# Two post-norm layers on one core: PSUM banks, the transposing of x, and the placing of a quantizer's work

**Profiler page.** The page is one execution under the profiler, slowest core; times in us unless marked ns, Lnnn a source line. Parts: engine busy times, 40 slices in busy tenths (PEclk is TensorE's granted clock), DMA queues, the critical chain, the costliest instruction groups (busy, mean ns, idle before and its releaser), DMA issues.

```text
span 905.0 us, 10964 instructions
## 1 busy us (share of the span) xinstructions
PE 862.5 (95%) x3984; PEld 409.3 (45%) x3984; DVE 581.1 (64%) x854; ACT 489.5 (54%) x614; POOL 380.3 (42%) x219
## 2 busy tenths in 40 slices
PE   7999999879999989999999999979899999999996
PEld 4556444334444434444455544424344444444442
DVE  1477968989989978998847767767721411321155
ACT  4778788657886778578624445777620322023110
POOL 0554546656576756485660103757520221022000
PEclk9999999999999999999999999989999999999998
DMA  9950812314132132411500000322110111000111
GB/s 346 416 243 1 318 31 57 69 36 104 43 88 56 64 91 67 114 33 38 129 1 1 1 1 15 65 56 56 33 32 1 24 24 47 0 1 1 47 49 45
DMA packets 83717, 64.29 MB, mean 71 GB/s; under 512 B 75216, under 2 KB 75984, under 8 KB 80848
## 3 DMA queue, kind: packets, MB, share of 16 engines
q1 hardware_dynamic: 83088, 62.56, 23.5%
q10 hardware_dynamic: 576, 1.05, 0.4%
HBM read 41.31 MB, written 4.19 MB: 50 GB/s over the span
## 4 chain that ended last, share of the span: by engine, by line
PE 62%; DVE 17%; issue 5%; ACT 5%; DVEq 5%; POOL 4%; DMA 1%; SPq 1%; ACTq 0%; POOLq 0%
PE bank L1027 13%; PE bank L1020 13%; PE bank L1110 13%; DVE big L1310 6%; PE bank L1084 5%; PE bank L903 5%; DVEq L1311 4%; PE bank L936 3%; DVE sring L1298 3%; PE bank L915 3%; PE bank L978 3%; PE bank L955 3%; POOL attn L568 2%; PE bank L947 1%; ACT x_nat L661 1%
## 5 line engine op out<-in xcount | busy, mean ns | idle before, releaser
L1027 PE MATMUL bank<-x_reg,big 128*128 128x512 f16 x1040 | 248.0, 386 | 13.5 <-ACT sring L723 13.5
L1020 PE MATMUL bank<-x_reg,big 128*128 128x512 f16 x1040 | 242.6, 380 | 9.4 <-DVE sring L1298 9.4
L1027 PEld LDWEIGHTS bank<-x_reg,big 128*128 128x128 fp8e4 (+1 forms) x1040 | 102.2, 99 | 142.3 <-ACT sring L723 19.5
L1298 DVE SCALAR_TENSOR_TENSOR sring<-bank,u_sc,sring 128x512 f32<-128x512 f32 x108 | 80.2, 742 | 133.0 <-PE bank L1027 100.9
L1020 PEld LDWEIGHTS bank<-x_reg,big 128*128 128x128 fp8e4 (+1 forms) x1040 | 101.3, 98 | 136.6 <-DVE sring L1298 11.1
L541 POOL TENSOR_TENSOR attn<-sring,attn 128x512 f16<-128x512 f32 x64 | 114.1, 1783 | 113.0 <-ACT attn L733 109.2
L1084 PE MATMUL bank<-big,attn 128*128 128x512 fp8e4 x512 | 121.0, 379 | 3.5 <-DVE x_reg L1386 3.1
L723 ACT ACTIVATE sring<-bank,g_sc 128x512 f32<-128x512 f32 x108 | 73.1, 677 | 89.5 <-PE bank L1020 89.4
L604 POOL TENSOR_TENSOR attn<-sring,attn 128x512 f16<-128x512 f32 x24 | 34.9, 1453 | 144.6 <-ACT attn L751 144.6
L1310 DVE TENSOR_TENSOR big<-big,attn 128x1408 f32<-128x1408 f32 x42 | 89.3, 2126 | 0.8
L568 POOL TENSOR_SCALAR attn<-big 128x1408 uint8<-128x1408 f32 x36 | 72.8, 2021 | 22.1 <-ACT attn L710 12.5
(11 more groups left out here) (144 smaller groups left out, 1051.9 us busy)
## 6 DMA issues: line engine op xcount, KB each, us to landing
big<-w_in SPq DMA_DIRECT2D x24, 704.0 KB, 4.4
big<-gate_T_in SPq DMA_DIRECT2D x4, 1024.0 KB, 11.9
big<-up_T_in SPq DMA_DIRECT2D x4, 1024.0 KB, 21.6
x_nat<-x_nat_in SPq DMA_DIRECT2D x4, 1024.0 KB, 21.9
big<-down_T_in SPq DMA_DIRECT2D x4, 1024.0 KB, 19.5
x_reg<-x_T_in SPq DMA_DIRECT2D x3, 1024.0 KB, 19.8
out<-x_nat SPq DMA_DIRECT2D x3, 1024.0 KB, 3.9
x_reg<-x_T_in ACTq DMA_DIRECT2D x4, 256.0 KB, 6.0
```

The lines of the kernel that those rows point to most:

```text
L1020: m = pe.matmul(gate_ps(n)[:, :], w, x, start=(i == 0), stop=(i == len(ops[0]) - 1))
L1027: m = pe.matmul(up_ps(n)[:, :], w, x, start=(i == 0), stop=(i == len(ops[1]) - 1))
L1298: STT(out=sring[:, n % 2, :], in0=up_ps(n)[:, :], scalar=sc, in1=sring[:, n % 2, :], op0=ALU.mult, op1=ALU.mult).then_inc(f.h, 1)
```

**Starting point.**

| | before |
|---|---|
| time of 3 runs | 908.28, 908.27, 906.72 us |
| profiled execution | 906.81 us, span 905.0 us |
| TensorE (PE) busy | 862.5 us, 95% |
| DVE busy | 581.1 us, 64% |
| ACT busy | 489.5 us, 54% |
| Pool busy | 380.3 us, 42% |
| matmul time in the chain that ended last | PE 62%, DVE 17% |
| mean granted TensorE clock | 0.99 |

**Reference program.**

```python
def attention(x, Wqkv, bqkv, Wo, bo):
    q, k, v = split(x @ Wqkv + bqkv)
    return softmax(q @ k.T / sqrt(128)) @ v @ Wo + bo

def bitlinear(x, w, scale):
    wq = sign(w) * (abs(w) > 0.7 * mean(abs(w)))
    return x @ (wq * scale).T

def nf4(w):
    flat = w.reshape(-1, 64)
    absmax = max(abs(flat), axis=1)
    idx = searchsorted(bounds, flat / absmax)     # 15 bounds
    return NF4_CODE[idx] * absmax

x = layernorm(x + attention(x, L0...))
x = layernorm(x + bitlinear(silu(bitlinear(x, gate)) * bitlinear(x, up), down))
x = layernorm(x + attention(x, L1...))
x = layernorm(x + (silu(x @ nf4(w1).T) * (x @ nf4(w2).T)) @ nf4(w3).T)
```

**Modification.** Gate and up rotate through all four banks of X, and each waits for the reader of the bank's contents of two tiles ago. The three batches of x that TensorE turned are split by ACT and DVE from x_nat and turned by DMA. Eight stripes are quantized in FFN 0, one in attention 1 (two steps for each batch) and three in FFN 1 as before. In FFN 0 ACT forms every whole number; in the stripes after it ACT forms those of odd steps and Pool those of even ones. The small maximum and scale matmuls that used the fourth bank go to banks of Y. The last output tile is computed in two halves of 256 columns, and the last layernorm has a shorter reciprocal square root. Normalizing batch 3 of x for FFN 1 moves from tile 8 to tiles 18 to 21, and some small maxima move by a few tiles.

```diff
-STRIPES0 = 9
-STRIPES1 = 12 - STRIPES0
-ONE_STEP = [n for n in range(3, N0) if n % NT0]
+STRIPES = {0: 8, 3: 1, 1: 3}
+BASE = {0: 0, 3: NQ * 8, 1: NQ * 9}
+LAST_STEP = 59
+ONE_STEP = [n for n in range(3, LAST_STEP + 1) if n % NT0]
+TWO_STEPS = [9, 12] + [NT0 * b + j for b in (1, 2) for j in (8, 10, 12)] + [NT0 * 3 + j for j in (8, 10)]
...
+ON_ACT = [m % NQ > 0 and (m < BASE[3] or m % NQ % 2 == 1) for m in range(NQ * 12)]
+ON_POOL = [m % NQ > 0 and not ON_ACT[m] for m in range(NQ * 12)]
...
-X_AT = [(0, 3, 1), (0, 9, 2), (0, 20, 3), (0, 27, 4), (0, 43, 5), (0, 58, 6), (1, 3, 9), (1, 8, 10), (1, 23, 11)]
+X_AT = [(2, 0, 0), (0, 3, 1), (0, 9, 2), (0, 20, 3), (0, 27, 4), (0, 43, 5), (0, 58, 6), (3, 0, 7), (3, TT, 8),
+        (1, 3, 9), (1, 8, 10), (1, 23, 11)]
...
         def gate_ps(n):
-            return X[(2 * n) % 3]
+            return X[(2 * n) % 4]
 
         def up_ps(n):
-            return X[(2 * n + 1) % 3]
+            return X[(2 * n + 1) % 4]
+
+        def last_ps(h):
+
+            return (Y[TT - 1], gate_ps(N1 - 1))[h][:, 0:256]
...
             def heights(steps):
                 for m in steps:
-                    if (m + 1) % NQ % 2:
+                    if m + 1 < len(ON_ACT) and ON_ACT[m + 1]:
                         whole(m + 1)
                     height(m)
...
             for b in range(B):
                 exps(1, b)
+                heights(steps_at(3, 2 * b))
                 if b + 1 < B:
                     q_evac(1, b + 1)
                 if b in (1, 2):
                     normalize(6 + b, (b + 2) % B, range(TT))
+                elif b == 0:
+                    heights(steps_at(3, 1))
                 pt_copy(1, b)
-                if b == 1:
-                    for kt in range(KT):
-                        act.wait_ge(fx_mm, kt + 1)
-                        act.activation(xh[B - 1][:, kt, :], X[XT[kt]][:, :], ACT.Copy, scale=XSCALE).then_inc(fx_hi, 1)
-                if b == 2:
-                    x_hi(at[1], 0)
+                if b in (1, 2):
+                    for t in range(TT):
+                        upper(3, TT * (b - 1) + t)
...
                 o_evac(1, b)
+                if b:
+                    heights(steps_at(3, 2 * b + 1))
...
-                if n == 0:
-                    pe.wait_ge(a.exp, 4 * (B - 1) + 1)
-                elif n == 1:
-                    pe.wait_ge(a.exp, 4 * (B - 1) + 3)
+                if n < 2:
+                    pe.wait_ge(a.exp, 4 * (B - 1) + 2 * n + 1)
                 else:
-                    pe.wait_ge(f.h, n - 1)
+                    pe.wait_ge(f.silu, n - 1)
...
-                if n == 0:
-                    pe.wait_ge(a.exp, 4 * (B - 1) + 2)
+                if n < 2:
+                    pe.wait_ge(a.exp, 4 * (B - 1) + 2 * n + 2)
                 else:
-                    pe.wait_ge(f.silu, n)
+                    pe.wait_ge(f.h, n - 1)
...
-                    if l == 1 and b == 1:
-                        x_transposes(B - 1, 7, fx_mm, ((a.exp, 8), (a.v_sb, 3), (a.q_sb, 3), (a.k_sb, 3)))
-                    if b == 2:
-                        x_transposes(0, 8 * l, a.xt_mm, ((a.exp, 12), (a.v_sb, 4), (a.q_sb, 4), (a.k_sb, 4)))
...
+            def down1_halves():
+
+                f, b, t = ff[1], B - 1, TT - 1
+                pe.wait_ge(f.y_rd, 4 * (b - 1) + t + 1)
+                pe.wait_ge(f.silu, N1)
+                for h in range(2):
+                    for j in range(NT1):
+                        rows = P if j < NT1 - 1 else LASTROWS
+                        for part, (hp, wp) in enumerate(down1_ops(b, j)):
+                            m = pe.matmul(last_ps(h), hp[0:rows, t * P:(t + 1) * P], wp[0:rows, j, h * 256:h * 256 + 256],
                                           start=(j == 0 and part == 0), stop=(j == NT1 - 1 and part == 2))
                     m.then_inc(f.d_mm, 1)
...
                 maxima(1, b)
                 if b:
                     y_evac(1, b - 1)
+                    steps(steps_at(3, 2 * b - 1))
...
                     pt_copy(1, b)
+                    steps(steps_at(3, 2 * b))
                 else:
                     pt_copy(1, b)
+                    steps(steps_at(3, 2 * b))
                     silu_up(1, 0)
                     rsqrt(6 + b, slice(0, TT)).then_inc(ln_st, 1)
...
+            def last_half(h):
+
+                dve.wait_ge(ff[1].d_mm, 4 * B + h)
+                y, sc = ytmp[:, 256 * h:256 * h + 256], sc_bc[:, 256 * h:256 * h + 256]
+                TTo(y, last_ps(h), sc, ALU.mult).then_inc(ff[1].y_rd, 1)
+                dve.drain()
+                x = x_tile(B - 1, TT - 1)[:, 256 * h:256 * h + 256]
+                x_rp = x.rearrange("q (p r) -> q r p", r=2)
+                TTo(x_rp, x_rp, y.rearrange("q (r p) -> q r p", r=2), ALU.add)
+                dve.drain()
+                dve.bn_stats(last_stats[:, h, :], x)
+                dve.drain()
```

More of the change, by code:

```diff
@@ L1 @@
 from contextlib import ExitStack
+import math
 import numpy as np
@@ L56 @@
 BIG = 2.0 ** 60
+ROOT_1 = 0.5 ** (1.0 / 3.0)
+ROOT_0 = (0.375 * ROOT_1) ** 0.2
+ROOT_BITS = float(0x5F3759DF + round(math.log2(ROOT_0) * 2 ** 23) - 2 ** 31)
 ONE = 8
@@ new lines @@
+BASE = {0: 0, 3: NQ * 8, 1: NQ * 9}
+LAST_STEP = 59
+ONE_STEP = [n for n in range(3, LAST_STEP + 1) if n % NT0]
+TWO_STEPS = [9, 12] + [NT0 * b + j for b in (1, 2) for j in (8, 10, 12)] + [NT0 * 3 + j for j in (8, 10)]
+CUM = {0: [sum(i <= n for i in ONE_STEP + TWO_STEPS) for n in range(N0)],
+       3: [NQ * 8 + n + 1 for n in range(2 * B)],
+       1: [NQ * 9 + min(NQ * 3, max(0, NQ * 3 * (n - 3) // 13)) for n in range(N1)]}
+assert all(CUM[p][-1] == BASE[p] + NQ * STRIPES[p] for p in STRIPES)
@@ L88, in steps_at @@
 def steps_at(phase, n):
-    cum, before = ((CUM0, 0), (CUM1, NQ * STRIPES0))[phase]
-    return range(cum[n - 1] if n else before, cum[n])
+    return range(CUM[phase][n - 1] if n else BASE[phase], CUM[phase][n])
 def tile_of(m):
-    phase = int(m >= NQ * STRIPES0)
-    return phase, next(n for n, c in enumerate((CUM0, CUM1)[phase]) if c > m)
+    phase = next(p for p in STRIPES if BASE[p] <= m < BASE[p] + NQ * STRIPES[p])
+    return phase, next(n for n, c in enumerate(CUM[phase]) if c > m)
@@ L105 @@
 X_NUM = {i: k for k, (_, _, i) in enumerate(X_AT)}
 X_TILES = {(phase, n + t): (TT * k + t, i, t) for k, (phase, n, i) in enumerate(X_AT) for t in range(TT)}
[L108 to L111, removed]
+W_AT = {{0: (0, n + 3), 3: (1, 3), 1: (1, n + 2)}[phase]: s for s, (phase, n) in enumerate(DONE_AT)}
+ROWS_AT = 8
+LAST_X_AT = 18
 MAX_AT = {3: 1, 5: 2, 7: 3, 8: 7, 10: 4, 11: 5, 13: 6}
-MAX3_AT = {38: 0, 42: 1, 46: 2, 50: 3}
@@ L185, in build @@
         mdiag = [rc[:, 0:P], view(attn, 6528, P), view(attn, 6528, P)]
[L187 to L192, removed]
+        rise_at = {0: ((big, 23072), (attn, 0), (attn, 5120)), 3: ((big, 2048), (big, 3456)), 1: ((big, 23072), (w_reg, 0))}
+        rise = {p: [view(reg, at, STRIPE) for reg, at in places] for p, places in rise_at.items()}
+        one_rise = {p: [view(reg, at, STRIPE // 2, BF16) for reg, at in places] for p, places in rise_at.items()}
+        t_act = {0: view(attn, 1408, 352, U8), 3: view(big, 4864, 352, U8), 1: view(attn, 5632, 352, U8)}
+        t_pool = {0: view(attn, 1760, 352, U8), 3: view(big, 5216, 352, U8), 1: view(attn, 6144, 352, U8)}
         w_st = [[view(attn, 3648, 704, F16), view(attn, 4352, 704, F16)],
@@ L478, in next_stripe @@
                 for s in range(NSTR + 2):
-                    if DONE_AT[s] == (phase, n):
+                    if DONE_AT[s] == (phase, n) or s == NSTR and phase == 3 and n is None:
                         sp.wait_ge(nf.rel, NQ * (s + 1))
@@ L489, in load_am3 @@
                 sp.dma_start(am3, w3_src(c)).then_inc(s_am3, 16)
+            for t in range(TT):
+                transposes(2, t + 1)
+            sp.wait_ge(a_tern, 8)
+            for s in range(4):
+                if s == 2:
+                    wait_xt(sp, 0)
+                sp.dma_start(amx[s], io["w12n"][s]).then_inc(s_amx[s], 16)
+            sp.wait_ge(a_tern, 10)
+            load_stripe(0)
+            load_stripe(1)
+            for s in range(4, 7):
+                sp.dma_start(amx[s], io["w12n"][s]).then_inc(s_amx[s], 16)
+            sp.wait_ge(v_am, 1)
+            sp.dma_start(amx[0], io["w12n"][7]).then_inc(s_amx[0], 16)
             for n in range(2, N0):
@@ L501, in _ @@
             sp.dma_start(wo, io["wo"][1]).then_inc(s_wo1, 16)
+            for t in range(2 * TT):
+                transposes(3, t + 1)
+            next_stripe(3, None)
             for n in range(2, 3 * NT1 - 3):
@@ L508, in _ @@
                 sp.dma_start(io["out"][b], x_batch(b).rearrange("p (t f) -> p t f", t=TT)).then_inc(s_out, 16)
-            for t in range(TT):
+            for t in range(TT - 1):
                 sp.wait_ge(ln_last, t + 1)
                 sp.dma_start(io["out"][B - 1][:, t, :], x_tile(B - 1, t)).then_inc(s_out, 16)
```

(110 more changed lines are left out.)

123 lines of the change are left out of this document (61 added, 62 removed).

**After the run.** The edit cost 1.6% of the run time.

The changed kernel takes 921.3 us (median of 4 runs, 919.71 to 925.07) against 907.74 us (median of 4) for the kernel before: a ratio of 1.0157, 95% interval 1.0123 to 1.019. The profiled execution of the changed kernel took 920.62 us with a span of 918.8 us, 13.8 us more than the 905.0 us of before. TensorE issues the same sums less the 48 transposes of x, so the time went into its gaps and its slow stretches.

The account below looks back on a forecast made before the run. The prediction took TensorE to bound most of the kernel. Its terms, 11 (FFN 0) + 6 (start of FFN 1) + 5 (transposes) + 1 (last output) - 7 (attention 1), gave 16 us gained, so 892 us, range 884 to 902.

Parts of the forecast that it names:

- The cost of attention 1: Attention 1: 7 us lost, from quantizer steps on DVE and ACT between copies TensorE waits for, and x turned later by DMA.
- 17 us of steps: Attention 1: DVE, busy 63 of 90 us, takes eight quantizer steps, 17 us, part of the 7 us loss.
- a later x: Attention 1: DMA turns x later than TensorE did, counted within the 7 us loss.
- The gain of 5 us for 48 transposes: TensorE's 48 transposes of x, 5.7 us, go; counted as a gain of 5 us.
- FFN 0 was to gain 11 us: FFN 0: the fourth bank, with room left on the other engines on average, gains 11 of 18 us.
- The fourth bank: FFN 0 and start of FFN 1: another tile of about 5 us for TensorE's waits, gaining 11 and 6 us.
- The start of FFN 1: Start of FFN 1: slack absorbed only once, a gain of 6 of 17 us, clock included.
- The end of the kernel: Last output tile: computing it in halves gains 1 us, an estimate.
- eight steps of 2.13 us: FFN 0: DVE, at 90%, loses eight quantizer steps of 2.13 us each.
- The strongest rival: Attention 1 stalls 6 us per batch, 24 in all, ACT keeps FFN 0 slow: about 912 us; chance of slower 0.07.

**Why the prediction was wrong.**

It forecast a gain of 16 us, to 892 us; the kernel became slower, 921.3 us against 907.7. Two stretches lost 26 us, attention 1 13.5 and six tiles of FFN 0 12.7, and the gains elsewhere came to 12.4 net.

**The main cause.** Attention 1 lost 13.5 us, by three things: batches of x now turned by DMA, a stripe quantized between attention's own steps, and a collision of DVE with Pool at its start. With TensorE turning x there again the kernel took 914.55 us, with seven of the stripe's eight steps cut to 8 of 1408 columns 914.2 us. The second cause is a change of two lists of tile numbers: loads and maxima of the last weight were moved to one tile apart, and DVE waited for them. With those alone spread out the kernel took 917.15 us. With all three undone it took 902.83 us, 18.5 us less; that kernel leaves out most of one stripe, so that it lies below the kernel before shows no gain.

**The cost of attention 1 was named, but counted at 7 us.** It measured 13.5. The sum put 17 us of steps on a DVE that was idle for 27 of 90 us, and a later x, at 7 us together. The idle time isn't room where the steps stand in front of what TensorE waits for: one step of 1.6 us stood between a score batch's copies and the low half of x, another between the output sum and the layernorm. And the DMA path had no term of its own: for batch 3, from DVE's start on the low half of x to TensorE's start on it, the chain took 12.4 us (504.4 to 516.8 us) where TensorE's own 16 transposes take 1.75. The waits of 2.7 and 4.7 us and 2.4 us of half clock behind the second are the result: with x turned by TensorE they are gone. Of the 9.2 us lost from q and k of batch 2 on, 1.9 stay with x turned by TensorE, 5.2 with the small steps, and 0.5 with both.

**A third part of attention 1 had no term at all.** 4.3 us went before q and k of batch 2. There attend waited 4.0 us for DVE instead of 1.4, as DVE's four adds out of SBUF took 5.12 us instead of 2.49 beside Pool's adding of the output bias, which came late. The 2.6 us more of waiting and 1.7 us of slower clock behind it make up the 4.3. With loads, x and steps all undone 4.5 us were still lost there; with three banks on top, where the adds fall behind Pool's, nothing was. The overlap is read from the traces; Pool's work wasn't moved by itself.

**The gain of 5 us for 48 transposes was counted apart from that.** In attention 1 the 3.5 us did go, but the DMA path took their place and more. In attention 0 TensorE waited 2.6 us for the turned x in place of 1.75 us of transposes.

**FFN 0 was to gain 11 us; it lost 2.4.** Up to tile 46 it gained 8.8. The step that failed there is that the sum had no term for the moved loads; the change lists them as small maxima moved by a few tiles. Tiles 46 to 51 then lost 12.7 us; spread loads bring back 7.2 of those in the trace and 4.2 us of the time. The remaining 5.5 us go with ACT's wait of 3.4 us for a staging slot of x and with a wait of TensorE of 3.3 us for DVE's copies at the end of the batch; neither was tried.

**The fourth bank was given the credit for FFN 0 and FFN 1.** It moves TensorE's starts 4 to 5 us ahead, but with three banks the changed kernel took 921.93 us, the same. A bank lets TensorE run ahead of the others; it doesn't make them finish earlier. In FFN 0 the waits of gate and up did fall, from 9.6 us before to 3.5, but the down projection's waits for Pool and DVE rose from 3.4 to 11.7 us. Also with loads, x and steps undone four banks and three took 902.83 and 903.78 us: the lead of 4.2 us at the end of FFN 0 was lost in that collision in attention 1. The start of FFN 1 gained 2.6 us, not 6: by its tile 11 it had gained 6.7 and by tile 22 it had given back 4.1, which wasn't taken apart.

**What held.** The end of the kernel, with the halved last output and the shorter root, gained 1.0 us, as estimated; it wasn't tried alone. DVE's load in FFN 0 fell by more than the eight steps of 2.13 us that were counted: by 32 us between 200 and 440 us, as a step also took 1.8 us on the mean instead of 2.1. The strongest rival had attention 1 lose 24 us and FFN 0 stay slow because ACT forms all whole numbers. Attention 1 lost about half of that, and up to tile 46 FFN 0 was faster, so the second half isn't borne out; ACT's share wasn't tried alone.

**What to carry to other kernels.**

Before moving work into a stage where an engine looks idle, write down what stands right behind it in that engine's order: a step of 1.6 us before a copy, a layernorm or a half of x can be paid in full by whoever waits. Price a transfer that replaces an on-chip step by its whole chain (split, issue one by one, landing), not by its bandwidth, and read every changed list of tile numbers as a distance between a load and its use. A deeper buffer shows as a lead in the producer's starts; ask where the lead is cashed before adding it to the sum. And an edit that shifts two engines against each other can make their work in SBUF overlap: look at both timelines there.

**What the runs showed of the hardware.**

DVE and Pool, both reading from SBUF, held each other up. In attention 1 of the changed kernel Pool's bias add runs until 476.5 us, and the stripe's next whole number follows on Pool until 478.3. DVE's four adds of two SBUF operands take 5.12 us, single ones from 0.68 to 1.84 us:

```profile
461.30 15.22 POOL L554 TENSOR_TENSOR x_nat<-x_nat,w_reg 128x512 f32<-128x512 f32 x12 [5.94 <-DMA w_reg<-bo_in]
474.31 5.12 DVE L1413 TENSOR_TENSOR x_nat<-x_nat,x_reg 128x512 f32<-128x512 f32 x4
476.61 1.68 POOL L600 TENSOR_SCALAR big<-big 128x1408 uint8<-128x1408 f32 x1
```

Before, Pool had ended with its bias add at 464.6 us, and the same four took 2.49 us, none above 0.69:

```profile
449.87 14.74 POOL L525 TENSOR_TENSOR x_nat<-x_nat,w_reg 128x512 f32<-128x512 f32 x12 [2.20 <-DMA w_reg<-bo_in]
470.36 2.49 DVE L1391 TENSOR_TENSOR x_nat<-x_nat,x_reg 128x512 f32<-128x512 f32 x4
```

The Trainium skill, page "SBUF — State Buffer", section "SBUF: two separate sides", states that a DVE operation with two SBUF inputs and a GpSimd operation that reads SBUF take a shared pair of ports in turn, each for its whole length. The trace agrees: the longest DVE add, 1.84 us, is close to one of its own (0.62 us, 2.49 over 4) and one Pool add (1.27 us, 15.22 over 12) together. With the steps small, where Pool has hardly anything behind its bias add, the four took 4.08 us. Pool was late because its bias comes behind the last stripe's transposes in the same DMA queue (issue at 457.55 us, before at 445.67), which is how moving a stripe's end by some tiles reached attention 1.

A TensorE that had waited ran at the lower of its two clocks in some cases and not in others. After 4.7 us without work the granted clock was 0.50, which is 1.2 GHz, for 5 us, and 12 matmuls took 5.15 us. After 2.7 us ahead of q and k of batch 3 it stayed at 1.00, and the 24 matmuls took 5.34 us as before. After 3.0 us ahead of attend it was 0.50 in one run (loads, x and steps undone) and stayed at 1.00 in another (steps small):

```profile
471.60:477.00 5.40, 5.34 (x7) 2.22 (x8) 1.58 (x4) 0.00 (x0) 0.00 (x0) 0.50 0.00 0
478.60:482.00 3.40, 3.40 (x9) 1.51 (x8) 1.20 (x3) 0.60 (x1) 0.00 (x0) 1.00 0.00 0
```

So the same wait cost 3 us more in one trace than in the other. Single executions of one kernel differ by some us here, and this may be part of it.
